# Power of the norm alone on GpSimd, tap sums as a tree, slots normalised on VectorE, and a new order on all engines

### What does this kernel compute?

```python
# h[b,t,:] = sum over 7 taps k of x[b,t+k,:] * tanh(x[b,t+6,:] @ W[:,:,k].T)
h = _L0_tok_ref(x, L0_tok_weights)
m = _layernorm(h)                     # (h - mean) / sqrt(var + 1e-5)
h = h + (m + softmax_over_queries(masked(m Wq (m Wk)^T)) / sqrt(128) @ (m Wv))
n = _layernorm(h)
e = argmax(n @ Wg + bg)               # one of 8 experts per row
h = h + (relu(n @ W1[e] + b1[e]) @ W2[e] + b2[e])
```

### Which lines change?

The norm's sum with epsilon goes to VectorE and the power stays on GpSimd. The shift of the first norm is one operation of VectorE (into a tile of its own) and the scale plus one is ScalarE's; for the second norm the routed rows carry mean and rstd. GpSimd sums taps 0 to 3 as (0+1)+(2+3). Slots are normalised on VectorE, in four buffers instead of two. The order in `step` changes on all four engines, and so do the steps of `begin_table(0)`, `end_table(0)`, `turn_table(0)` and `taken_slots`.

```diff
-            def normal(mean, var, moments_ready, steps, rstd_ready, g):
-                pool.wait_ge(moments_ready, g.count(1, 1))
-                pool.tensor_tensor(var, var, eps_s[0:HALF, :], ALU.add).then_inc(steps, 1)
-                pool.tensor_tensor(mean, zero_s[0:HALF, :], mean, ALU.subtract).then_inc(steps, 1)
-                pool.wait_ge(steps, g.count(3, 1))
-                pool.tensor_tensor(var, var, power_s[0:HALF, :], ALU.pow).then_inc(steps, 1)
-                pool.wait_ge(steps, g.count(3, 3))
-                pool.tensor_tensor(mean, mean, var, ALU.mult).then_inc(rstd_ready, 1)
...
             def norm_h2(g):
+                var = rows[0:HALF, g.of(2), :, RSTD]
+                pool.wait_ge(spread2_ready, g.count(1, 1))
+                pool.tensor_tensor(var, var, power_s[0:HALF, :], ALU.pow).then_inc(rstd2_ready, 1)
+
+            def sum_taps(g, a, b):
+                if b == a + 1:
+                    pool.wait_ge(conv_mul, g.count(TAPS, b + 1))
+                else:
+                    pool.wait_ge(pool_sum, g.count(3, 2))
+                pool.tensor_tensor(prod[:, g.of(2), a], prod[:, g.of(2), a], prod[:, g.of(2), b], ALU.add)\
                     .then_inc(pool_sum, 1)
...
             def step(t, s):                                     # GpSimd
-                if s == 19:
-                    taken_slots()
+                if in_groups(s, 2):
+                    sum_taps(t + -2, 2, 3)
+                    sum_taps(t + -2, 0, 2)
+                if in_groups(s, 4):
+                    norm_h2(t + -4)
                 if in_groups(s, 5):
+                    route(t + -5, 0)
+                    route(t + -5, 1)
                     route(t + -5, 2)
                     route(t + -5, 3)
                 if in_groups(s, 2):
                     norm_h(t + -2)
                 if in_groups(s, 1):
-                    sum_tap(t + -1, 1)
-                if in_groups(s, 2):
-                    up_h(t + -2)
-                if in_groups(s, 1):
-                    sum_tap(t + -1, 2)
-                    sum_tap(t + -1, 3)
-                if in_groups(s, 3):
-                    norm_h2(t + -3)
-                if in_groups(s, 4):
-                    route(t + -4, 0)
-                    route(t + -4, 1)
+                    sum_taps(t + -1, 0, 1)
+                if s == 20:
+                    taken_slots()
...
             def step2(t, s):                                    # ScalarE
...
-                    act.activation(xs[:, j.of(2)], row[:, 0:D], ACT.Identity, bias=row[:, SHIFT:SHIFT + 1],
-                                   scale=row[:, RSTD:RSTD + 1]).then_inc(xs_ready, 1)
...
+            def add_eps_h(g):                                   # VectorE
+                dve.wait_ge(moments1_ready, g.count(1, 1))
+                var = norm1[0:HALF, g.of(2), :, 1]
+                dve.tensor_scalar(var, var, EPS, None, ALU.add).then_inc(spread1_ready, 1)
+
+            def shift_h(g):
...
+                dve.scalar_tensor_tensor(shift1[0:HALF, g.of(2)], norm1[0:HALF, g.of(2), :, 0], -1.0,
+                                         norm1[0:HALF, g.of(2), :, 1], ALU.mult, ALU.mult).then_inc(shift1_ready, 1)
...
             def step2(t, s):                                    # VectorE
+                if in_slots(s, 0):
+                    j = t
+                    dve.wait_ge(slot_loaded[j.of(RING)], j.uses(RING, 16, 16))
+                    row = tl[:, j.of(RING)]
+                    dve.tensor_scalar(xs[:, j.of(XS)], row[:, 0:D], row[:, MEAN:MEAN + 1], row[:, RSTD:RSTD + 1],
+                                      ALU.subtract, ALU.mult).then_inc(xs_ready, 1)
...
             def step(t, s):                                     # VectorE
...
+                if s == 19:
+                    end_table(0)
...
+                if s == 18:
+                    begin_table(0)
...
+                    moments_h2(t + -3)
+                if in_groups(s, 4):
+                    place_own(t + -4)
+                if in_groups(s, 3):
+                    add_eps_h2(t + -3)
...
             def step(t, s):                                     # TensorE
...
                 if in_groups(s, 0):
                     turn_h(t)
+                if in_groups(s, 1):
+                    values(t + -1)
                 if in_groups(s, -1):
-                    conv(t + 1, 3)
+                    conv(t + 1, 4)
+                if s == 0:
+                    value_means()
+                if in_groups(s, -1):
+                    conv(t + 1, 5)
+                if in_groups(s, 1):
+                    read(t + -1)
+                if in_groups(s, -1):
+                    conv(t + 1, 6)
+                if in_groups(s, 0):
+                    turn_m(t)
+                if s == 17:
+                    turn_table(0)
+                if in_groups(s, 2):
+                    ranks(t + -2)
...
```

More of the change, by code:

```diff
@@ L69, in audio_tower @@
     ROW = D + 3
-    SHIFT, RSTD, TOKEN = D, D + 1, D + 2
+    MEAN, RSTD, TOKEN = D, D + 1, D + 2
     SLOTS = (N + E * 127) // 128
@@ L86, in audio_tower @@
     OUTS = 8
+    XS = 4
     x_rows = x.rearrange("b t c -> (b t) c")
@@ L128, in audio_tower @@
         b2_s = sb("b2_s", [128, E, D])
-        eps_s = sb("eps_s", [128, TILES])
         power_s = sb("power_s", [128, TILES])
-        zero_s = sb("zero_s", [128, TILES])
-        one_s = sb("one_s", [128, TILES])
         ramp = sb("ramp", [128, E])
@@ L150, in audio_tower @@
         up1 = sb("up1", [128, 2, TILES])
+        shift1 = sb("shift1", [128, 2, TILES])
         std1 = sb("std1", [128, TILES])
@@ L198, in audio_tower @@
         tl = sb("tl", [128, RING, ROW])
-        xs = sb("xs", [128, 2, 128])
+        xs = sb("xs", [128, XS, 128])
         xsT = sb("xsT", [128, 2, 128])
@@ L246, in audio_tower @@
         moments1_ready = sem("moments1_ready")
-        norm1_steps = sem("norm1_steps")
+        spread1_ready = sem("spread1_ready")
+        shift1_ready = sem("shift1_ready")
         rstd1_ready = sem("rstd1_ready")
@@ L265, in audio_tower @@
         moments2_ready = sem("moments2_ready")
-        norm2_steps = sem("norm2_steps")
+        spread2_ready = sem("spread2_ready")
         rstd2_ready = sem("rstd2_ready")
@@ L309, in audio_tower @@
         WARM_UP = 12
-        CONSTS = 24
+        CONSTS = 21
         block = ctx.enter_context(nc.Block())
@@ L471, in _ @@
             pool.memset(onehot[:, :, TILES, :], 0.0).then_inc(consts_made, 1)
-            pool.memset(eps_s[:, :], EPS).then_inc(consts_made, 1)
             pool.memset(power_s[:, :], -0.5).then_inc(consts_made, 1)
-            pool.memset(zero_s[:, :], 0.0).then_inc(consts_made, 1)
-            pool.memset(one_s[:, :], 1.0).then_inc(consts_made, 1)
             pool.memset(mean_s[:, :], 1.0 / D).then_inc(consts_made, 1)
@@ L515, in norm_h @@
-            def norm_h(g):
[L516 to L523, removed]
-            def norm_h2(g):
-                normal(rows[0:HALF, g.of(2), :, SHIFT], rows[0:HALF, g.of(2), :, RSTD], moments2_ready, norm2_steps,
-                       rstd2_ready, g)
@@ L529, in sum_tap @@
[L529 to L534, removed]
+            def norm_h(g):
+                var = norm1[0:HALF, g.of(2), :, 1]
+                pool.wait_ge(spread1_ready, g.count(1, 1))
+                pool.tensor_tensor(var, var, power_s[0:HALF, :], ALU.pow).then_inc(rstd1_ready, 1)
@@ L539, in route @@
                     pool.wait_ge(token_written, g.count(1, 1))
-                    pool.wait_ge(rstd2_ready, g.count(1, 1))
                     pool.wait_ge(place_ready, g.count(1, 1))
@@ L623, in tanh, with up_h @@
                 act.activation(bank, bank, ACT.Tanh).then_inc(conv_tanh, 1)
+            def up_h(g):
+                act.wait_ge(rstd1_ready, g.count(1, 1))
+                if g.at_least(2):
+                    act.wait_ge(hm_ready, g.count(1, -1))
+                act.activation(up1[0:HALF, g.of(2)], norm1[0:HALF, g.of(2), :, 1], ACT.Identity, bias=1.0)\
+                    .then_inc(up1_ready, 1)
             def normalize_h(g):
                 act.wait_ge(rstd1_ready, g.count(1, 1))
+                act.wait_ge(shift1_ready, g.count(1, 1))
                 if g.at_least(2):
@@ L630, in normalize_h @@
                     ins = act.activation(m[0:HALF, g.of(2), j, :], tiles_of(h_bank)[:, j, :], ACT.Identity,
-                                         bias=norm1[0:HALF, g.of(2), j, 0:1], scale=norm1[0:HALF, g.of(2), j, 1:2])
+                                         bias=shift1[0:HALF, g.of(2), j:j + 1], scale=norm1[0:HALF, g.of(2), j, 1:2])
                 ins.then_inc(m_ready, 1)
@@ L639, in add_m @@
                     ins = act.activation(hm[0:HALF, g.of(2), j, :], tiles_of(h_bank)[:, j, :], ACT.Identity,
-                                         bias=norm1[0:HALF, g.of(2), j, 0:1], scale=up1[0:HALF, g.of(2), j:j + 1])
```

(151 more changed lines are left out.)

### What did one profiled run look like?

How to read it: one execution, slowest core, us unless ns; L and a number is a source line. 1 busy time by engine, 2 the same in 40 slices (tenths; PEclk the granted TensorE clock), 3 DMA queues, 4 the chain that set the end, 5 groups by cost and what they waited for, 6 DMA issues and landing times.

```text
span 352.1 us, 7013 instructions
## 1 busy us (share of the span) xinstructions
PE 315.6 (90%) x1711; PEld 225.9 (64%) x1711; DVE 274.3 (78%) x995; ACT 242.5 (69%) x713; POOL 257.2 (73%) x365
## 2 busy tenths in 40 slices
PE   7889999999999999999999988643999999999950
PEld 6446566666666666666666556432799999999940
DVE  0678899999999999999999997536477777777730
ACT  3658977877877877887887783631477777777720
POOL 4423858988988988988988987345777777777771
PEclk9999999999999999999999996896699999999995
DMA  5591011011011021011000000150135433333210
GB/s 146 182 343 32 3 30 54 8 60 55 8 60 54 10 62 52 11 59 53 9 31 23 10 31 22 38 124 16 52 98 155 110 100 95 107 88 96 64 38 0
DMA packets 28855, 22.77 MB, mean 65 GB/s; under 512 B 4243, under 2 KB 26390, under 8 KB 28688
## 3 DMA queue, kind: packets, MB, share of 16 engines
q1 hardware_dynamic: 24528, 14.03, 14.6%
q0 software_dynamic: 4288, 8.30, 7.1%
HBM read 13.42 MB, written 9.48 MB: 65 GB/s over the span
## 4 chain that ended last, share of the span: by engine, by line
PE 66%; POOL 13%; issue 6%; DVE 5%; ACT 4%; DMA 3%; SPq 1%; POOLq 0%; DVEq 0%; ACTq 0%
PE conv_bank L1147 17%; PE conv_bank L1270 5%; POOL routed L542 4%; PE conv_bank L1297 4%; PE read_banks L1179 4%; PE y_bank L1170 3%; PE y_bank L1189 3%; PE k_bank L1189 3%; PE read_banks L1270 2%; POOL prod L534 2%; PE read_banks L1297 2%; PE conv_bank L1289 2%; ACT m L630 2%; POOL norm L511 2%; POOL rows L511 2%
## 5 line engine op out<-in xcount | busy, mean ns | idle before, releaser
L1147 PE MATMUL conv_bank<-xT,tokw 128*128 128x500 f32 x224 | 108.1, 594 | 0.7 <-ACT xT L617 0.7
L569 POOL DMA_INDIRECT out_dram<-done_rows,tl x70 | 68.0, 972 | 23.0 <-issue 22.7
L778 DVE TENSOR_TENSOR prod<-conv_bank,xT 128x500 f32<-128x500 f32 x112 | 74.6, 668 | 7.1 <-ACT conv_bank L623 6.9
L542 POOL DMA_INDIRECT routed<-rows,row_at x64 | 63.4, 991 | 21.2 <-issue 21.2
L534 POOL TENSOR_TENSOR prod<-prod 128x500 f32<-128x500 f32 x48 | 60.1, 1252 | 10.2 <-DVE prod L778 7.5
L623 ACT ACTIVATE conv_bank<-conv_bank 128x500 f32<-128x500 f32 x112 | 62.1, 593 | 5.8 <-PE conv_bank L1147 5.6
L1147 PEld LDWEIGHTS conv_bank<-xT,tokw 128*128 128x128 f32 x224 | 37.6, 190 | 35.3 <-issue 22.0
L1020 DVE TENSOR_TENSOR res<-tl,b_s 128x128 f32<-128x128 f32 x70 | 20.5, 292 | 23.6 <-PE conv_bank L1270 9.9
L717 ACT ACTIVATE xs<-tl 128x128 f32<-128x128 f32 x70 | 33.8, 483 | 0.0
L630 ACT ACTIVATE m<-h_bank,norm 125x128 f32<-125x128 f32 x64 | 24.1, 456 | 8.9 <-POOL norm L513 8.9
L687 ACT ACTIVATE vs<-read_banks,rden 125x136 f32<-125x136 f32 x64 | 18.7, 374 | 14.5 <-DVE rden L861 14.5
(11 more groups left out here) (212 smaller groups left out, 780.6 us busy)
## 6 DMA issues: line engine op xcount, KB each, us to landing
tl<-routed SPq DMA_DIRECT2D x70, 65.5 KB, 2.0
x_in<-in_x_dram SPq DMA_DIRECT2D x16, 256.0 KB, 2.9
out_dram<-done_rows,tl POOLq DMA_INDIRECT x70, 2.3
w_s<-in_L_ffn_W_dram SPq DMA_DIRECT2D x1, 1024.0 KB, 6.0
w_s<-in_L_ffn_W_dram SPq DMA_DIRECT2D x2, 512.0 KB, 7.8
b_s<-in_L_ffn_b_dram SPq DMA_DIRECT2D x1, 1024.0 KB, 9.3
routed<-rows,row_at POOLq DMA_INDIRECT x64, 2.3
routed<-padding_rows SPq DMA_DIRECT2D x9, 65.5 KB
```

The costliest lines, as they stand in the source:

```text
L542: pool.indirect_dma_start(out=routed, out_offset=bass.IndirectOffsetOnAxis(ap=row_at[:, g.of(2), j:j + 1], axis=0), in_=rows[:, g.of(2), j ...
L569: pool.indirect_dma_start(out=out_rows, out_offset=bass.IndirectOffsetOnAxis(ap=tl[:, j.of(RING), TOKEN:ROW].bitcast(UINT32), axis=0), in_ ...
L778: dve.tensor_tensor(prod[:, g.of(2), k].rearrange("p (b t) -> p b t", b=PER), w, xT[:, g.of(2), :, k:k + L], ALU.mult).then_inc(conv_mul, 1)
L1147: pe.matmul(bank_of_tap(g, k), tokw[:, k, :], xT[:, g.of(2), :, TAPS - 1:TX], start=True, stop=True).then_inc(conv_mm, 1)
```

### How fast was the old version?

| | before |
|---|---|
| median of three runs | 353.03 us |
| the profiled execution, and its span | 353.81 us, 352.1 us |
| busy in the span: PE, DVE, ACT, POOL | 315.6, 274.3, 242.5, 257.2 us |
| busy from 140 to 180 us (40 us of part 1): PE, DVE, ACT, POOL | 39.64, 38.65, 32.78, 35.24 us |
| busy from 230 to 247 us (17 us of the drain): PE, DVE, ACT, POOL | 6.54, 8.49, 4.83, 8.90 us |
| busy from 280 to 300 us (20 us of part 2): PE, DVE, ACT, POOL | 20.00, 14.55, 14.77, 15.13 us |
| granted clock of TensorE at 100 to 140, 230 to 247, 247 to 260, 280 to 300 us | 1.00, 0.78, 0.76, 1.00 |

### What did the forecast say?

The prediction took TensorE as the limit through the sixteen groups, its turn of m recurring every 13.1 us. Its terms gave 353.0 - 1.5 + 7.7 + 1.9 - 0.7 = 360.4 us; it forecast 360, between 354 and 365.

### What happened to the run time?

New time over old: 1.0407, so slower.

| | before | after |
|---|---|---|
| median (four runs each) | 352.87 us | 368.50 us (366.98 to 369.88) |
| ratio, 95% interval | | 1.0407 (1.0367 to 1.0447) |
| profiled execution, its span | 353.81, 352.1 us | 366.98, 365.2 us |
| busy in the span: PE, DVE, ACT, POOL | 315.6, 274.3, 242.5, 257.2 us | 309.6, 298.0, 225.9, 230.3 us |

The kernel is 4% slower: 15.6 us by the medians, 13.1 us between the spans of the two profiled executions. GpSimd and ScalarE are busy 27 and 17 us less, VectorE 24 us more.

A forecast was written before the change was run, and what follows sets the result against it.

The forecast's parts named there:

- The taken slots: In the drain: GpSimd works them out behind six more routes of 0.98 + 0.31 us, delaying VectorE's second slot table 7.7 us.
- The first slots behind the table: In the drain: first normalisations follow VectorE's second slot table, so turn, copy and first layer come after it, about 1.9 us more.
- Part 1: In the sixteen groups: TensorE stays the limit, VectorE stays under the period; gain 0.1 us a group, 1.5 us in all.
- The shorter norms in the drain: In the drain: shorter norms were to take 0.7 us off the time.
- TensorE's cover: Between the turns of h and m: about 0.7 us less TensorE work, while GpSimd's norm chain loses about as much.
- The other side: In TensorE's group period: closed gaps gain 0.6 us a group, 9 us over 15 groups, giving 352.9 us; faster had chance 0.09.
- Part 2: In the slots, every 1.26 us: normalisation just fits VectorE's 0.30 us wait per slot, so no change.

### Why was the prediction right in direction and wrong in size?

The kernel took 368.5 us and 360 was forecast, with 354 to 365 as the range. Two things cost the time. In part 1, the sixteen groups, the shift of the first norm (minus the mean over the deviation, 125 x 4 elements), which VectorE now computes, waits for a tap sum of GpSimd: 1.21 us in place of 0.16, which makes a group 13.58 us long in place of 13.1; with the sum held back until the shift is done, the time fell from 368.5 to 357.8 us. In the drain, GpSimd works out the taken slots (what the first half of the slot table took) behind eight routes, and VectorE's second half of the table waits 7.27 us for them; with them ahead of the routes, the time fell to 361.4 us. With both edits it was 349.6 us, 1.2% below the kernel before, which took 354.45 us beside it.

**The taken slots: right.** The prediction took six more routes of 1.29 us, 7.7 us, from GpSimd's new order. The table waited 7.27 us, 7.0 more than the 0.30 of the kernel before, and the kernel before with that one call moved became 7.7 us slower.

**The first slots behind the table: right.** It put 1.9 us on the turn, the copy and the first layer of the first slot, which follow its normalisation on VectorE and so the table. From that normalisation to the first hidden sum it took 2.97 us (258.04 to 261.01), where the hidden sum had followed the table by 1.0 us (246.61 to 247.61): 2.0 us.

**Part 1: wrong, and this is the step that failed.** The prediction said that VectorE's three new operations are small, that its first tap sum would get rid of its clash with GpSimd, and that VectorE so stays under the period: a gain of 0.1 us a group. The period grew by 0.46 us. The first tap sum did get rid of the clash, with 0.67 us after 1.50. But the shift, counted as a small operation, got it, for the new order on GpSimd puts a tap sum right behind the power that the shift waits for. The choice of the expert (`onehot`) waits for the next sum besides, 0.44 us in place of 0.18. So VectorE did not stay under the period: it is busy 39.14 of 40 us, where it was 38.65, and the chain of waits, which had run along TensorE, runs along VectorE. The first tap sum had stood off the chain; the shift stands on it, between the norm and the turn of m. The last turn of m came 6.8 us later, where 1.5 us earlier was forecast: this term alone was off by 8.3 us. At the fifteenth turn the loss was 9.5 us; the last period was the longer one in the kernel before (14.82 us, after 12.08), where TensorE's granted clock was lower, 0.66 after 1.00, and how much of these 2.7 us the clock made is open. The drain came out 2.3 us cheaper than its terms, so the first hidden sum was 13.4 us late where 7.4 were forecast. The medians lie 15.6 us apart, 2.5 more than the two profiled spans, since the profiled execution of the changed kernel was the shortest of its four and that of the kernel before, 353.81 us, lay above its median.

The Trainium skill, page "SBUF — State Buffer", section "Who interferes with whom", says that a VectorE instruction with two SBUF inputs contends with a GpSimd instruction that reads SBUF, and that the order of issue, not the shape, decides which of them blocks. For the sums the trace agrees: the shift, with both inputs in SBUF, was issued 0.04 us behind the sum and ended 0.01 us behind it. For GpSimd's power it does not: the power also reads two SBUF tensors, and VectorE's `logits`, two SBUF inputs as well, started 0.05 us behind it (147.40) and took its usual 0.19 us, while the power went on to 148.39. The kernel before shows the same with a sum of VectorE:

```profile
160.31 1.01 POOL L511 TENSOR_TENSOR rows<-rows,power_s 125x4 f32<-125x4 f32 x1
...
160.42 0.67 DVE L789 TENSOR_TENSOR prod<-prod 128x500 f32<-128x500 f32 x1
```

So that sum, which the prediction read as one that ran alone in 0.67 us, ran beside the power: what held VectorE in these rows is a sum of GpSimd, not its power.

**The shorter norms in the drain: partly seen, beside a gain that the sum left out.** They were put at 0.7 us. From the last group's sum of read and residual to the first step of its choice (`scaled`), the stretch of its norm, it took 3.83 us before (237.36 to 241.19) and 3.45 after (241.99 to 245.44): 0.4 us. From the last turn of m to that sum it took 12.8 us before (224.60 to 237.36) and 10.6 us after (231.39 to 241.99): 2.2 us less, which also holds the norm of the group ahead. In the kernel before VectorE waited 4.10 us in this stretch, and its chain of waits shows for what:

```profile
233.30 3.94 DMA routed<-rows,row_at
...
237.36 0.69 DVE rows L868
```

These are rows on their way to DRAM; the changed kernel waits 0.19 us at this place, and for TensorE. The prediction had no term for the end of this wait. How the 2.2 us divide between it, the norm and the clock is not shown.

**TensorE's cover: right.** The prediction held that TensorE loses about 0.7 us of work between the turns of h and m and that the chain of the norm gets shorter by as much. From the first statistics of the norm to ScalarE's first m it took 4.23 us before (164.53 to 168.76), and 3.42 with the shift free (153.51 to 156.93): 0.8 us. With the shift free, TensorE turned m with no idle time ahead and the period was 13.04 us, near the 13.0 that was forecast.

**The other side.** The forecast named a way to 352.9 us, by closed gaps inside TensorE's period worth 0.6 us a group. That size does not come out of its rows: if two convolutions take 1.68 us, three take 2.52, only 0.2 us less than the 2.73 measured. With the shift free the period was 0.08 us shorter than before. The 0.12 us that the forecast read as waiting for m stand in the chain as "issue", time in which the engine waited for nothing that the profile shows.

**Part 2: right.** VectorE's normalisation, 0.36 us a slot, went into idle time, and the 70 writes took 88.9 us after 89.8.

### What carries over to other kernels?

Where two engines block each other, the loss is no property of one instruction: taking it off one moves it to whichever instruction next meets the other engine's long operation. Here it went from a tap sum off the chain to the shift on it, and with the shift freed to two other small operations, where about 0.8 us of waiting a group left TensorE as the limit. So look, for every operation on the critical chain that reads two SBUF tensors, at what GpSimd starts when its input becomes ready; a wait of 0.28 us on GpSimd gave back 10.7 us here. And for a step that happens once, such as a table in a drain, list what stands ahead of it on its engine in the new order: here eight issues of 1.28 us.

### What did the runs show of the hardware?

In these runs the wait for the other engine had about the length of what was left of GpSimd's sum, whatever the size of the operation that waited. The change's sums stalled at least two operations of VectorE: the shift (125 x 4 elements, 0.16 us alone, 1.21 us beside a sum) and, at a smaller price, the choice of the expert (`onehot`), 0.19 us at the shortest and 0.44 us in the median of its sixteen. A tensor sum of 128 x 500 on GpSimd took 1.24 us in the median. GpSimd's power on 125 x 4 elements took 1.04 us and did not stall VectorE: `logits`, started 0.05 us behind it, took 0.19 us.
